# Decoder block on eight cores: the value products split between bank 7 and head 7's score bank

**Profile.** How to read it: one execution, slowest core, us unless ns; L and a number is a source line. 1 busy time by engine, 2 the same in 40 slices (tenths; PEclk the granted TensorE clock), 3 DMA queues, 4 the chain that set the end, 5 groups by cost and what they waited for, 6 DMA issues and landing times.

```text
span 47.6 us, 1064 instructions; the slowest of 8 cores (46.8 to 47.6 us)
## 1 busy us (share of the span) xinstructions
PE 43.2 (91%) x385; PEld 37.0 (78%) x385; DVE 25.6 (54%) x84; ACT 26.2 (55%) x89; POOL 7.0 (15%) x25
## 2 busy tenths in 40 slices
PE   1999999999999998999999999999999999999400
PEld 1887989549965666867876889999999999999200
DVE  1005824499980223796961412892698995177430
ACT  0934337399986124029765931399999947620000
POOL 5650871000000040000000030019100000000000
PEclk9999999999999999999999999999999999999999
DMA  0381058899999999999989820000000000000001
GB/s 0 31 269 32 0 118 275 265 243 304 320 279 300 310 334 279 372 341 300 399 314 300 305 87 0 7 0 0 0 0 0 0 0 0 0 14 0 0 0 55
DMA packets 1733, 6.96 MB, mean 146 GB/s; under 512 B 320, under 2 KB 832, under 8 KB 1344
## 3 DMA queue, kind: packets, MB, share of 16 engines
q1 hardware_dynamic: 1440, 6.43, 43.7%
q10 hardware_dynamic: 288, 0.46, 3.1%
HBM read 6.83 MB, written 0.07 MB: 145 GB/s over the span
## 4 chain that ended last, share of the span: by engine, by line
PE 90%; DVE 3%; issue 1%; DVEq 0%
PE even L527 18%; PE odd L540 17%; PE odd L324 8%; PE even L434 5%; PE even L383 4%; PE even L482 4%; PE even L474 3%; PE odd L395 2%; PE odd L434 2%; PE odd L488 2%; PE even L333 2%; PE odd L339 2%; PE odd L474 2%; PE even L365 2%; PE odd L365 1%; PE odd L327 1%
## 5 line engine op out<-in xcount | busy, mean ns | idle before, releaser
L540 PE MATMUL odd<-expert_in,hid 128*128 128x128 f32 x72 | 9.0, 275 | 0.0
L540 PEld LDWEIGHTS odd<-expert_in,hid 128*128 128x128 f32 x72 | 8.5, 192 | 0.0
L656 ACT ACTIVATE hid<-even,ffn_in 128x128 f32<-128x128 f32 x24 | 6.5, 369 | 1.3 <-PE even L527 1.3
L527 PE MATMUL even<-x3T,expert_in 128*128 128x128 f32 x48 | 6.4, 277 | 0.0
L324 PE MATMUL odd<-zeros 128*128 128x128 bf16 x41 | 5.1, 284 | 1.0 <-DVE zeros L671 1.0
L527 PEld LDWEIGHTS even<-x3T,expert_in 128*128 128x128 f32 x48 | 5.8, 192 | 0.0
L279 POOL TENSOR_TENSOR rstd<-var_eps,minus_half 128x1 f32<-128x1 f32 x4 | 2.2, 549 | 21.8 <-ACT squares L571 20.1
L324 PEld LDWEIGHTS odd<-zeros 128*128 128x128 bf16 x41 | 4.1, 132 | 1.2 <-DVE zeros L671 1.0
L656 ACT ACTIVATE hid<-pre,ffn_in 128x128 f32<-128x128 f32 x12 | 3.6, 388 | 0.8 <-DVE pre L777 0.8
L813 DVE SCALAR_TENSOR_TENSOR acc<-odd,mix,acc 128x128 f32<-128x128 f32 x8 | 2.8, 351 | 2.0 <-PE odd L540 1.9
L527 PE MATMUL even<-x3cT,expert_in 128*128 128x128 f32 x24 | 3.0, 278 | 0.0
(11 more groups left out here) (192 smaller groups left out, 78.8 us busy)
## 6 DMA issues: line engine op xcount, KB each, us to landing
expert_in<-expert_w SPq DMA_DIRECT2D x3, 1536.0 KB, 15.3
down_b_in<-down_b SPq DMA_DIRECT2D x1, 576.0 KB, 20.6
crows<-ctx_rows SPq DMA_DIRECT2D x1, 416.0 KB, 7.4
cT<-ctxT SPq DMA_DIRECT2D x1, 400.5 KB, 6.0
cross_in<-cross_pack ACTq DMA_DIRECT2D x1, 257.5 KB, 5.9
key_in<-key_pack ACTq DMA_DIRECT2D x1, 194.0 KB, 3.5
x_in<-x_pack SPq DMA_DIRECT2D x1, 128.0 KB, 3.3
wv_in<-w_v SPq DMA_DIRECT2D x1, 64.0 KB, 3.3
```

The lines of the kernel that those rows point to most:

```text
L527: last = mm(up_bank[e % 4][:, i * P:(i + 1) * P], up_in(e, i), x3cT[:] if e < UNSCALED else x3T[:], start=True, stop=True)
L540: last = mm(b, hid[:, e % 4, i, :], down_in(e, i), start=(i == 0), stop=(e < E and i == IT - 1))
L656: a.activation(hid[:, e % 4, i, :], pre[:, e, i, :] if e < UNSCALED else up_bank[e % 4][:, i * P:(i + 1) * P], ACT.Gelu, bias=ff("up_b")[: ...
```

**Old kernel.**

- median of 3 runs: 49.34 us (49.26 to 49.48)
- profiled execution: 49.37 us, span of its slowest core 47.6 us
- spans of the eight cores: 46.8 to 47.6 us
- granted TensorE clock, mean of a core: 0.99 to 1.00
- TensorE busy: 43.2 us, 91% of the span
- VectorE busy: 25.6 us, 54%
- ScalarE busy: 26.2 us, 55%
- share of the chain that ended last: TensorE 90%, VectorE 3%

**Reference program.**

```python
# causal self-attention of the first sublayer (input already layer-normed), 8 heads of 16
qkv = (x @ w_qkv).reshape(B, T, 3, H, hd)
q, k, v = ...                                    # transposed to (B, H, T, hd)
scores = jnp.einsum('bhqd,bhkd->bhqk', q, k) * scale
scores = jnp.where(causal[None, None], scores, -jnp.inf)
q_proj = jnp.einsum('bhtd,hd->bht', q[..., :3], dirs)
k_proj = jnp.einsum('bhtd,hd->bht', k[..., :3], dirs)
scores = scores + head_scales[None, :, None, None] * q_proj[..., :, None] * k_proj[..., None, :]
attn = jax.nn.softmax(scores, axis=-1)
out = jnp.einsum('bhqk,bhkd->bqhd', attn, v).reshape(B, T, C)
return out @ w_out
# then: x = x + attention; x = x + cross-attention over 1601 context rows;
#       x = x + mixture of 8 experts (top 2) and a shared one, scaled by its peak
```

**Change tried.** The value product of the core's own half stays in bank 7, ahead of the even scores. That of the other half is issued behind the even scores, into columns 256 to 383 of bank 5, the bank of head 7's score. ScalarE copies the own half's values alone; VectorE copies the other half's, between the maxima of the even and of the odd heads. Masks are written for banks 4 and 6 first, for 7 once ScalarE's copy is done, then heads 1, 3 and 5 are scored; the mask and the score of head 7 follow when VectorE's copy is done.

```diff
@@ TensorE @@
             pe.wait_ge(wv_loaded, 16)
-            mm(bank(7)[:, 0:C], xnT[:, 0:P], wv_in[:], start=True, stop=True)
-            mm(bank(7)[:, C:2 * C], xnT[:, P:T], wv_in[:], start=True, stop=True).then_inc(v_filled, 1)
+            mm(bank(7)[:, 0:C], xnT[:, 0:P], wv_in[:], start=True, stop=True).then_inc(v_filled, 1)
...
             for n in range(GROUPS):
                 score_head(n)
+            mm(bank(5)[:, T:T + C], xnT[:, P:T], wv_in[:], start=True, stop=True).then_inc(v_filled, 1)
             pe.wait_ge(q_ready, 2)
-            for b in (4, 5, 6):
-                mask(b)
+            mask(4)
+            mask(6)
             pe.wait_ge(v_ready, 1)
             mask(7)
-            for n in range(GROUPS, H):
+            for n in range(GROUPS, H - 1):
                 score_head(n)
+
+            pe.wait_ge(v_ready, 2)
+            mask(5)
+            score_head(H - 1)
@@ ScalarE @@
             act.wait_ge(v_filled, 1)
-            for t in range(2):
-                last = copy(v[:, t, :, 0:3:2, :], bank(7)[:, t * C:(t + 1) * C].rearrange(
-                    "p (g j d) -> p g j d", j=2, d=D))
-            last.then_inc(v_ready, 1)
+            copy(v[:, 0, :, 0:3:2, :], bank(7)[:, 0:C].rearrange("p (g j d) -> p g j d", j=2, d=D)
+                 ).then_inc(v_ready, 1)
@@ VectorE @@
             max_head(0)
             max_head(1)
             max_pair(2)
+            dve.wait_ge(v_cleared, 1)
+            dve.wait_ge(v_filled, 2)
+            dve.wait_ge(v_ready, 1)
+            d.tensor_copy(v[:, 1, :, 0:3:2, :], bank(5)[:, T:T + C].rearrange("p (g j d) -> p g j d", j=2, d=D)
+                          ).then_inc(v_ready, 1)
             max_pair(4)
             max_pair(6)
             keep_heads(0, slice(0, 2), 2)
```

**Estimate beforehand.** TensorE's order of work was taken to set the end; the wait at head 7 delays what follows by 0.65 us: 49.34 + 0.65, less a little for earlier scores, gives 49.95 us, between 49.65 and 50.25.

**Effect.** The edit cost 2.0% of the run time.

The changed kernel takes 50.25 us (50.18 to 50.32, 4 runs) where the kernel before takes 49.30 (49.06 to 49.48, 4 runs): ratio 1.0195, 95% interval 1.0148 to 1.0242. It is 0.95 us slower.

What follows compares the result with a forecast made beforehand.

Steps and rivals of the forecast that it cites:

- Nothing is gained ahead of the even scores: Before the even scores: moving the 0.22 us second value product gains next to nothing; the second key copy ends 0.15 us before them.
- When VectorE's copy ends: On VectorE behind the even heads' maxima (end 10.52 us): copy takes 0.27 us, ends at about 10.8; signal 0.1 to 0.2.
- What head 7 costs by itself: On TensorE after the copy: about 0.1 us for one mask, estimated 0.45 for the lone score; scores done at about 11.5.
- What is caught up: At the turns: first 1.1 us late, part caught up; VectorE's third copy of turned heads 0.65 to 0.7 late, nothing given back later.
- Where the blame lay: At head 7's score: the new wait for VectorE's value copy, behind the even maxima, is what counts; every turn stands behind it.

**Why the prediction had the direction right and the size too small.**

The prediction said 49.95 us, 0.65 us slower, for this reason: TensorE takes its work in order, head 7's score waits for VectorE's value copy, and all turns of the probabilities stand behind it. Measured were 50.25 us beside 49.30, so 0.95 us slower. That is at the upper edge of its range, 49.65 to 50.25; by the ratio, 1.0195 times the 49.34 it started from would be 50.30. Point by point:

- **Nothing is gained ahead of the even scores: right.** From the turn of the other half's tokens (L350) to the first even score it took 1.50 to 1.66 us before and 1.47 to 1.66 after, over the eight cores. The scores start 0.14 to 0.15 us behind the second key copy, whether the second value product is ahead of them (8.47 - 8.32, core 4) or not (the piece of 0.14 us ahead of them on core 2).
- **When VectorE's copy ends: nearly right.** It was put at 2.33 us after the first even score and came at 2.25 (10.51 - 8.26), because it starts at 10.23 while the last maximum is shown as running until 10.32. The signal to TensorE took 0.06 us and not 0.1 to 0.2.
- **What head 7 costs by itself: a step that failed.** The sum had about 0.1 us for the mask, from a group of four in 0.54, and an estimated 0.45 for the lone score, which it took from no row. The chain shows 0.28 and 0.62, together 0.90 in place of 0.55. A share of the group holds for masks that follow one another (behind the moved product three took 0.33 us, four 0.44); this one stands between scores. And the odd scores run side by side: eight instructions of four heads take 0.65 us, two of one head 0.62. As the copy and its signal came 0.17 us sooner than in the sum, the first turn was 1.32 us late and not 1.13: 0.19 us of the miss.
- **What is caught up: the other step that failed.** The work up to the end of the sixth turn was put at 2.3 us and took 2.53 (11.48 to 14.01): the first two turns 0.59 in place of 0.44, the turn behind the bias products 0.28 in place of 0.22. VectorE's third copy of turned heads was 1.10 us late against the first even score (5.79 against 4.69), not 0.65 to 0.7. That is 0.19 us from head 7, 0.23 from this stretch and 0.04 from the turn's end to the copy. The prediction let nothing be given back behind it; 0.17 was, so the cross-attention started 0.93 us late.
- **Where the blame lay: half right.** The prediction named the wait as what counts. With the wait removed alone (the product in bank 3, head 7 still apart) the kernel took 49.87 us, 0.70 more than the 49.17 of the kernel before beside it, and the cross-attention started only 0.28 us sooner than in the changed kernel. With head 7 back among the other odd heads as well it took 49.30 us, 1.0019 of the kernel before (0.9996 to 1.0042).

**The main cause of the 0.95 us is that head 7's mask and score were split off from the other odd heads.** That is 0.57 us between the two kernels that differ in nothing else (49.87 and 49.30 us; in the traces 0.58 at the cross-attention). By itself the pair takes 0.83 us of TensorE's chain there (0.21 and 0.62); taking it out of its group saves 0.12 (masks 0.44 to 0.33, scores 0.65 to 0.64). The wait for VectorE's copy adds 0.28 us; the moved product with the split value copies 0.07. Together that is the 0.93 us by which the cross-attention starts late (7.88 against 6.95 us after the first even score).

How the parts add up depends on their order, since the waits between the turns give back about 0.4 us once (in the changed kernel the first two turns take 0.59 us in place of 0.77, the last 0.22 in place of 0.38). Split off in the kernel before, with no other change, head 7 delays the first turn by 0.73 us and the cross-attention by 0.33; behind the moved product, which has used up most of the slack, by 0.58.

Both of the kernels that give the 0.57 us are without the wait. Undoing the split while the wait stays was not run. An estimate from the rows says that it would give nothing back at the first turn: the wait ends 2.31 us after the first even score (10.57 - 8.26), and a mask (0.28) and four odd scores (0.65) behind it end at 3.24, against 3.22 in the changed kernel. The wait is what keeps head 7 from its group, so the prediction was right to see trouble there; the price is that of the second group more than that of the waiting.

Between the cross-attention and the end the changed kernel loses another 0.07 to 0.1 us: VectorE's last instruction comes 37.82 us after the first even score against 36.82, 1.00 us later. Its chain shows one group of eight expert products at 0.98 us where the others take 0.89. The changed kernel with two turns put ahead of head 7 loses the same in that stretch; the kernels without the wait do not. Why is open; no run was made for it.

The split was not a free choice. The moved value product lies in columns of bank 5 that the mask and the score do not write, and the wait is for the bank, not for the data. The Trainium skill, "PSUM — Partial Sum Buffer", section "PSUM bank collisions raise a hardware error", says that two engines must not be in one bank of the same partitions at once, even at different columns. No run here shows it. The kernels with the product in bank 3 keep to it by waits that order the accesses to that bank.

**What to carry to other kernels.**

Scores of 32 rows in different row groups are paid for by the group: one of them costs nearly what four cost (0.62 and 0.65 us), so a buffer that frees late for one of them either holds all four or costs a second group. Before a product is parked in a bank that a later group needs, look for a bank whose next reader comes behind the copy anyway. Here bank 3 was such a one: VectorE's copy out of it ended 2.26 us after the first even score and ScalarE read it for head 6's exponential from 2.56 (core 3, with head 7 apart). With head 7 among the others the move then cost about 0.1 us (49.30 against 49.17, not clear of noise) instead of 0.95. And the slack on TensorE's path (0.4 us here) is spent once: two changes that each look nearly free may not be so together.

**What the runs showed of the hardware.**

**A change between full-height and 32-row weights leaves a gap.** The weight loads of core 3, of the kernel with bank 3 and head 7 apart (start, duration, engine, line, idle before):

```profile
8.49 0.30 PEld L370 LDWEIGHTS even<-wv_in,xnT 128*128 128x128 f32 x2 [0.33 <-issue]
8.71 0.32 PEld L327 LDWEIGHTS odd<-masks,identb 128*128 128x128 bf16 x3
9.24 0.31 PEld L364 LDWEIGHTS odd<-k,q 32*128 32x128 f32 x6 [0.21 <-issue]
9.88 0.10 PEld L327 LDWEIGHTS odd<-masks,identb 128*128 128x128 bf16 x1 [0.33 <-issue]
10.09 0.29 PEld L364 LDWEIGHTS odd<-k,q 32*128 32x128 f32 x2
10.72 0.42 PEld L386 LDWEIGHTS even<-ident,probs 128*128 128x128 f32 x4 [0.33 <-ACT probs L605]
```

From 32 rows (`32*128`) to full height (`128*128`) the loads pause 0.33 us with nothing to wait for ("issue"). The other way they pause 0.21 us behind three masks and 0.11 behind head 7's single one (9.98 to 10.09); from the value product to the masks, both at full height, there is no pause. The last row's pause is put down to ScalarE, but in the same kernel with all four odd heads together the same 0.33 us stands before the turns as "issue". By the Trainium skill, "TensorEngine Tiling (Array Packing)", section "Key Properties", changing the tiling mode drains the engine; the trace agrees. Splitting head 7 off adds two such changes.

**A lone 32-row score is as long as four.** One head (x2) took 0.62 us, three (x6) 0.64 and four (x8) 0.64 to 0.65 in the chains. The same section of the Trainium skill says that different tiles can load and multiply in parallel, and the trace agrees.
